# Max tiles at the border of two turns: 40 made ahead in place of 48, the other eight made in the next turn

### What does this kernel compute?

```python
def _L2_conv_ref(x, Wq, bq, Wk, bk, Wv, bv, Wo, bo):
    ...
    xt = x.reshape(b, c, t).transpose(0, 2, 1)
    Q = xt @ Wq + bq
    K = xt @ Wk + bk
    V = xt @ Wv + bv
    ...
    S = jnp.einsum('bhqd,bhkd->bhqk', Qh, Kh) / math.sqrt(HEAD_DIM)
    A = jax.nn.softmax(S, axis=-1)
    Y = jnp.einsum('bhqk,bhkd->bhqd', A, Vh)
    Y = Y.transpose(0, 2, 1, 3).reshape(b, t, c)
    O = Y @ Wo + bo
    out = xt + O
    return out.transpose(0, 2, 1).reshape(b, c, h, w)
```

### What does the change do?

In turn 3, the max tiles made ahead for turn 4 are 40 in place of 48. Turn 4 is then eight tiles behind, and at each of its first eight odd points (1, 3, ... 15) it makes one tile more, so that from point 16 on every tile stands where it stood before. The entry of turn 5, which runs alongside turn 4, gets its steps at the same points as before. All other turns are as they were. The same count goes into the programs of TensorE, VectorE, ScalarE, GpSimd and SyncE.

```diff
+LEFT = 8
...
+def made_ahead(turn):
+
+    return AHEAD - (LEFT if turn == CROWDED + 1 else 0)
+
+
+def max_tiles(turn, point):
+
+    tiles = [AHEAD + tile for tile in tiles_at(point)]
+    short = LEFT - point // 2 if turn == CROWDED + 1 and point < 2 * LEFT else 0
+    if short and point % 2:
+        tiles.append(AHEAD + 4 * (point // 4) + (3 if point % 4 == 1 else 4))
+    return [tile - short for tile in tiles]
...
-                    along = Alongside(enter(turn + 1), ENTER_STEPS[layer], points, AHEAD, LATE_POINTS[slot_layer(turn)[1]])
+                    along = Alongside(enter(turn + 1), ENTER_STEPS[layer] - AHEAD + made_ahead(turn + 1), points, made_ahead(turn + 1),
+                                      LATE_POINTS[slot_layer(turn)[1]])
...
-                    yield from max_of_first_unit(s, layer)
+                    yield from max_of_first_unit(s, layer, made_ahead(turn))
...
-                        for m, tile in enumerate(tiles_at(point)):
-                            entry.turn()
-                            max_tile(s, layer, AHEAD + tile)
+                        for m, tile in enumerate(max_tiles(turn, point)):
+                            if m < len(tiles_at(point)):
+                                entry.turn()
+                            max_tile(s, layer, tile)
                             if point % 4 == 1 and m == 0 and i:
                                 mix23(s, i - 1)
```

More of the change, by code:

```diff
@@ L581, in turn_maxima, with max_of_first_unit @@
                 ins.then_inc(S["max_tile"], 1)
-            def max_of_first_unit(s, layer):
-                for tile in range(AHEAD):
+            def max_of_first_unit(s, layer, count):
+                for tile in range(count):
                     max_tile(s, layer, tile)
@@ L1016, in enter @@
                     yield from idle(LAND_STEPS[2])
-                    yield from max_of_first_unit(s, 2)
+                    yield from max_of_first_unit(s, 2, made_ahead(turn))
                 if layer == 3:
@@ L1022, in enter @@
                     yield from idle(LAND_STEPS[3])
-                    yield from max_of_first_unit(s, 3)
+                    yield from max_of_first_unit(s, 3, made_ahead(turn))
             mixes = [0]
@@ L1030, in attention @@
                     if layer >= 2:
-                        for tile in tiles_at(point):
-                            entry.turn()
-                            shift_after(s, layer, AHEAD + tile)
+                        for m, tile in enumerate(max_tiles(turn, point)):
+                            if m < len(tiles_at(point)):
+                                entry.turn()
+                            shift_after(s, layer, tile)
                     else:
@@ L1124, in enter @@
                     yield from split(s)
-                    yield from idle(LAND_STEPS[2] + AHEAD)
+                    yield from idle(LAND_STEPS[2] + made_ahead(turn))
                 if layer == 3:
@@ L1130, in enter @@
                     yield from split(s)
-                    yield from idle(LAND_STEPS[3] + AHEAD)
+                    yield from idle(LAND_STEPS[3] + made_ahead(turn))
             tile_0 = [0]
```

### What does the profiler show before the change?

One profiled execution on the slowest core, in us unless ns is written; L12 is line 12 of the kernel. 1 busy time (PEld: TensorE's weight loads), 2 busy tenths in 40 slices (PEclk: granted clock), 3 DMA queues, 4 the chain that ended last, 5 costly groups with the idle time before them and its releaser, 6 DMA issues.

```text
span 645.8 us, 15315 instructions; the slowest of 8 cores (642.0 to 645.8 us)
## 1 busy us (share of the span) xinstructions
PE 587.1 (91%) x6571; PEld 247.0 (38%) x6571; DVE 499.8 (77%) x915; ACT 424.7 (66%) x546; POOL 75.9 (12%) x82
## 2 busy tenths in 40 slices
PE   4879999997888778999999999999999999999996
PEld 3545455342332222543333334343334343333432
DVE  3472445877679996889999788999887999999571
ACT  2464365787785335697776668676668776777782
POOL 3000030022060000041000304000302300001100
PEclk9999999998987779999999999999999999999998
DMA  5000025015071000062000004400001700000000
GB/s 164 0 2 1 1 97 164 0 66 195 1 163 36 2 2 1 3 146 56 2 2 8 3 1 99 102 3 5 6 2 32 168 3 3 3 8 3 2 35 33
DMA packets 12552, 26.10 MB, mean 40 GB/s; under 512 B 2980, under 2 KB 3236, under 8 KB 12356
## 3 DMA queue, kind: packets, MB, share of 16 engines
q1 hardware_dynamic: 12196, 25.04, 14.4%
q10 hardware_dynamic: 288, 0.08, 0.1%
HBM read 2.65 MB, written 1.05 MB: 6 GB/s over the span
## 4 chain that ended last, share of the span: by engine, by line
PE 67%; DVE 16%; issue 7%; ACT 5%; POOL 3%; DMA 2%; ACTq 0%; DVEq 0%; POOLq 0%
PE side_ps L471 21%; PE mix_ps L754 14%; PE score_ps L471 14%; DVE row_max L1512 8%; PE side_ps L476 3%; PE mix_ps L722 3%; PE score_ps L683 2%; PE score_ps L679 2%; DVE probs L1648 2%; PE mix_ps L743 2%; ACT probs L1336 1%; ACT probs L1330 1%; PE side_ps L722 1%; PE side_ps L708 1%; DMA k_wide<-k_low 1%
## 5 line engine op out<-in xcount | busy, mean ns | idle before, releaser
L1512 DVE TENSOR_REDUCE row_max<-side_ps 128x1 f32<-128x512 f32 x489 | 306.5, 681 | 32.3 <-PE side_ps L471 29.5
L1336 ACT ACTIVATE probs<-score_ps 128x1024 f32<-128x1024 f32 x256 | 249.4, 1021 | 84.6 <-PE score_ps L471 84.4
L471 PE MATMUL side_ps<-k_wide,q_wide 96*32 96x512 bf16 x1956 | 193.8, 384 | 8.1 <-DVE row_max L1512 5.3
L471 PE MATMUL score_ps<-q_wide,k_wide 98*32 98x512 bf16 x2048 | 178.6, 379 | 3.0 <-ACT probs L1336 2.8
L754 PE MATMUL mix_ps<-probs,v_pad 128*32 128x512 f32 x1024 | 132.8, 592 | 0.8 <-ACT probs L1336 0.8
L1330 ACT ACTIVATE probs<-probs,row_shift 128x1024 f32<-128x1024 f32 x68 | 77.9, 1146 | 54.4 <-DVE probs L1648 54.1
L1648 DVE TENSOR_SCALAR_CACHE_REDUCE probs<-score_ps 128x1024 f32<-128x1024 f32 x68 | 82.4, 1217 | 25.3 <-PE score_ps L683 14.7
L471 PEld LDWEIGHTS side_ps<-k_wide,q_wide 96*32 96x32 bf16 x1956 | 53.2, 95 | 112.2 <-DVE row_max L1512 51.5
L471 PEld LDWEIGHTS score_ps<-q_wide,k_wide 98*32 98x32 bf16 x2048 | 57.7, 97 | 79.4 <-issue 34.1
L683 PE MATMUL score_ps<-k_wide,q_wide 128*128 128x512 f32 x128 | 55.9, 518 | 13.0 <-DVE probs L1648 10.4
L754 PEld LDWEIGHTS mix_ps<-probs,v_pad 128*32 128x32 f32 x1024 | 32.3, 110 | 23.6 <-ACT probs L1336 3.5
(11 more groups left out here) (168 smaller groups left out, 502.6 us busy)
## 6 DMA issues: line engine op xcount, KB each, us to landing
q_wide<-q_high SPq DMA_DIRECT2D x20, 256.0 KB
k_wide<-k_high SPq DMA_DIRECT2D x20, 256.0 KB
q_wide<-q_high SPq DMA_DIRECT2D x4, 512.0 KB
k_wide<-k_high SPq DMA_DIRECT2D x4, 512.0 KB
q_wide<-q SPq DMA_DIRECT2D x4, 512.0 KB
k_wide<-k SPq DMA_DIRECT2D x4, 512.0 KB
weights_sb<-weights SPq DMA_DIRECT2D x1, 1168.0 KB, 11.5
x_in<-x SPq DMA_DIRECT2D x2, 512.0 KB, 7.5
```

The source lines that it names most:

```text
L471: ins = pe.matmul(tile[rows, :], left[:, rows], right, start=start, stop=stop, tile_position=(0, 32 * strip))
L1336: act.activation(probs[:, n % RING, :], score_ps[n % 2][:, :], ACT.Exp, scale=SCALE[layer]).then_inc(S["probs_ready"], 1)
L1512: vec.tensor_reduce(row_max[s][:, i:i + 1], tile[:, :], AX.X, ALU.max).then_inc(S["max_taken"], 1)
```

### What were the times without the change?

| | before |
|---|---|
| median of 3 runs | 650.73 us |
| lowest of them | 648.55 us |
| the profiled execution, its own time | 647.6 us |
| span of its slowest core (642.0 to 645.8 us on the eight) | 645.8 us |
| TensorE busy | 587.1 us (91%) |
| VectorE busy | 499.8 us (77%) |
| ScalarE busy | 424.7 us (66%) |
| 200 to 210 us (late part of turn 3): TensorE / VectorE busy, granted clock | 9.25 / 9.33 us, 0.67 |
| 220 to 230 us (late part of turn 3) | 7.38 / 9.71 us, 0.84 |
| 240 to 250 us (end of turn 3, border) | 7.90 / 5.91 us, 0.79 |
| 250 to 260 us (start of turn 4) | 9.45 / 7.75 us, 1.00 |
| 260 to 280 us (turn 4), 20 us | 20.00 / 16.07 us, 1.00 |

### What was predicted before the run?

VectorE was taken to set the pace in late turn 3 and to be the tighter limit early in turn 4. The terms -4.6 and +3.3 us gave -1.3 us, likeliest 649.0 us, range 645.5 to 652.0 us.

### What happened to the run time?

The kernel now needs 0.64% more time.

| | before | after |
|---|---|---|
| median | 649.56 us (10 runs) | 653.59 us (10 runs) |
| lowest | 648.11 us | 652.21 us |
| ratio, 95% interval | | 1.0064 [1.0046, 1.0082] |
| the profiled execution, its own time | 647.6 us | 653.39 us |
| its spans, eight cores | 642.0 to 645.8 us | 647.0 to 651.5 us |

What follows compares the result with a forecast made beforehand.

Steps and rivals of the forecast that it cites:

- VectorE gets 5.0 us free in late turn 3, of which 0.4 us is lost: 4.6 us: Late turn 3: eight reductions fewer at 0.62 us free 5.0 us, TensorE close behind takes 0.4 us; gain 4.6 us.
- The border doesn't change, since the first extra tile stands behind the wait that ends it: Border of turns 3 and 4: VectorE's 5.08 us idle stay unfilled, the first extra tile coming at point 1; no change.
- The eight tiles cost 3.3 us in turn 4, and VectorE is the tighter limit: First sixteen points of turn 4: VectorE needs 2.9 us more for twenty-four reductions, plus 0.4 us gaps; loss 3.3 us.
- The strongest way to the other side: Turn 3 frees only 3 us at the low clock, turn 4's banks run out and cost 5 us: about 652.5 us.

### Why was the prediction wrong: the operand's store was left out?

The prediction was a gain of 1.3 us and 649.0 us, in a range of 645.5 to 652.0 us. The kernel took 653.59 us, some 4 us more than before, so the sign is wrong. The stretches named below are cut at marks of VectorE, and their lengths are medians over the eight cores of one profiled execution: late turn 3, from its first reduction for turn 4 to its last inverse of turn 3 (`row_inv`); the border, from there to its first reduction in turn 4; the start of turn 4, from there to the negation of unit 1 (`neg_max`). By the traces the three came out at -2.55, +3.72 and +3.97 us, where -4.6, 0 and +3.3 us were forecast. Step by step:

**VectorE gets 5.0 us free in late turn 3, of which 0.4 us is lost: 4.6 us.** The first half nearly holds, the second was mis-sized. VectorE has 4.4 us less to do (46.53 to 42.10 us, slowest core of each), but the stretch shrinks by 2.55 us only (48.06 to 45.51 us), so some 2 us are lost in place of 0.4 us. VectorE waits more often for TensorE's tiles: its gaps in the stretch grow from 1.7 to 3.6 us on these cores. It didn't set the pace alone before either: of the chain of waits in this stretch 29.4 us were VectorE's and 13.1 us TensorE's before, and 20.4 and 18.5 us after (medians of the cores). The length goes with the clock: on the core that was granted 0.88 in this stretch it took 42.93 us, on one with 0.72 it took 46.36 us, with the same work.

**The border doesn't change, since the first extra tile stands behind the wait that ends it.** This is the step that failed, and it is the main cause of the measured outcome. It asked only which reductions run at the border, not what else is tied to the number of a tile. The maxima of turn 4's first unit are turned, copied and stored into the operand at tile 38, and TensorE's first score of turn 4's attention waits for that store, with turn 3's last twenty-four mixes behind it. With 48 tiles ahead the copy for that store began 10.7 us before VectorE's last inverse of turn 3; with 40 it begins 1.8 us before it, the 1.91 us of the DMA lie on the critical path, and the border goes from 5.28 to 9.00 us. Two runs show it from both sides. With the store moved four tiles forward and all else of the change kept, the border takes 5.53 us and the kernel as long as before (1.000 [0.9977, 1.0023]). With no tile moved and the store alone made late in the kernel before, the border takes 8.29 us and the kernel 1.0042 [1.0020, 1.0064] of its time. The same move forward in the kernel before changes nothing that shows (0.9997 [0.9979, 1.0015]).

**Part of those 3.7 us is TensorE's clock.** With the late store in the kernel before, the border took 6.75 and 6.77 us on the two cores whose clock was full there, 1.5 us above 5.28 us, and 8.12 to 9.74 us on the six at 0.64 to 0.80. In the changed kernel all eight are at 0.65 to 0.80. On most cores, before and after, TensorE is at half speed (a granted clock of 0.50, the lower of its two levels, 1.2 and 2.4 GHz) as the last tiles of turn 3 run. In the kernel before it then works on almost without a stop, and the border is granted 0.95 to 1.00. After the change it stands still for about 2 us, waiting for the DMA, and on the slowest core its next eight score matmuls and twenty-four mixes run at half speed (1.71 us for eight mixes, where 0.9 to 1.07 us were enough before). The Trainium skill, "TensorE: Matmul & The Clock Gate", section "HAM oscillation — how this bites in real kernels", describes a wait for a DMA after which the next work starts at the lower clock. The traces agree in part. With the late store in the kernel before, the clock of three cores was at 1.00 in the standstill and at 0.50 when work had resumed; on three others it was at 0.50 already and stayed there, and on two it rose to 1.00 during the same wait and stayed. What decides between these is not shown.

**The eight tiles cost 3.3 us in turn 4, and VectorE is the tighter limit.** A little low in size, and right about the limit only in part: the start of turn 4 grew by 3.97 us (13.25 to 17.22). VectorE is busy there for 16.05 us where 16.1 us were forecast, but its gaps come to 1.2 us, not 0.4 us. TensorE, forecast to need 1.8 us more, is busy for 2.7 us more (12.88 to 15.55 us). The chain of waits in this stretch grew by 2.7 us on VectorE (2.4 to 5.1 us) and by 1.1 us on TensorE (10.1 to 11.3 us): the two hand over to each other. A run with each of the eight reductions made twice shows how little room VectorE has left: its busy time grew by 4.3 us and the stretch by 3.2 us, to 20.4 us with VectorE busy for 20.36 us of it.

**The strongest way to the other side** of the prediction was that turn 3 gives up only 3 us and turn 4 takes the full 5 us: 652.5 us. Its first half is nearly what happened (2.55 us), its second not quite (3.97 us), and neither is the main cause. With the store moved four tiles forward the three stretches sum to 67.7 us against 66.6 us before, 1.1 us more by the traces, and the kernel's time showed no difference within 1.5 us either way. So even with the store in time, moving the eight tiles gave no gain that was seen: the late store is the main cause of the loss, but without it the forecast gain of 1.3 us doesn't show either.

The sum by traces is -2.55 + 3.72 + 3.97 = +5.1 us in the profiled executions; the medians of the kernel's time moved by 4.0 us. Of the 6.4 us between that sum and the forecast -1.3 us, 3.7 us are the border, 2.0 us late turn 3 and 0.7 us the start of turn 4.

### What carries over to other kernels?

When a count of work made ahead is changed, list everything that is tied to an index in that work, not only the work itself: a store, a turned operand, a negation. What matters is how long before its first reader each of these lands, in microseconds and on the chain; here a tie to "tile 38" meant 10.7 us between the copy and VectorE's last inverse among 48 tiles and 1.8 us among 40, and 7.2 us, with the store moved to tile 34, were enough. And work moved from one stretch into the next is free there only as far as its engine is idle: VectorE had 1.9 us of gaps in the first sixteen points (13.24 less 11.37), against 4.8 us of reductions, which leaves 2.9 us at least; 3.97 us were paid. Where two engines are nearly full and hand over to each other, read both from the chain of waits: the busy time of the fuller one names neither the gain nor the loss.

### What did the runs show that I had not expected?

- A late store cost up to twice as much by TensorE's clock as by its wait. With the store alone made late in the kernel before, the border took 6.75 us at a granted clock of 1.00, 1.5 us above the 5.28 us, and 9.74 us at 0.64 with the same instructions, another 3.0 us.
- The same wait went with three courses of the clock on the cores of one execution: it stayed at 0.50, fell from 1.00 to 0.50, or rose from 0.50 to 1.00.
- A store of 8 KB from SBUF to SBUF, issued by SyncE, took 1.91 to 1.97 us from issue to release. The Trainium skill, "DMA: Bandwidth & Descriptors", section "Anatomy of one DMA — SWDGE (gpsimd) path", gives a constant part of about 2.0 us, whatever the size, for a DMA on the GpSimd path. This store went by another path, and its time is close to that figure.
- Reductions that VectorE has back to back cost 0.60 us each, though each is listed with 0.68 us: neighbours overlap in the records, so a count of instructions times their listed mean is too high by an eighth. Four in a row are listed with 2.48 us for that reason (0.68 + 3 x 0.60), and eight are 4.8 us rather than the forecast 5.0 us.
